# Both groups of local scores back to back, the last pair of heads in the MLP's first bank

## What was changed

On TensorE, b0 and b1 follow a0 and a1 at once, and the queries' projection comes behind both. Step b1 goes to `mlp_bank[0]`, and VectorE reads it there. TensorE's wait for VectorE's read of a0 is gone; it waits instead, ahead of b1, for the MLP of two units before. The MLP's first hidden matmuls (they write `mlp_bank[0]`) now wait for VectorE's read of b1. The order of VectorE's and ScalarE's instructions stays. Steps b0 and b1 are turned and their values multiplied in the same banks as before.

```diff
@@ VectorE
                 if a is not None:
-                    scores("b1", a, att_bank[0])
+                    scores("b1", a, mlp_bank[0])
@@ TensorE, first_gates(m)
                 pe.wait_ge(mlp_act.sem, mlp_act.at("ht", m))
+                if m.back(-1).low < UNITS:
+                    pe.wait_ge(att_dve.sem, att_dve.at("sb1", m.back(-1)))
                 if m.back(1).exists():
                     pe.wait_ge(mlp_dve.sem, mlp_dve.at("ga", m.back(1)))
                 hidden(m, mlp_bank[0], 0, HC, 4).then_inc(mlp_pe.done("g0"), 1)
@@ TensorE, body(i)
                     att_scores("a", a, att_bank[0:2])
+                    if two is not None:
+                        pe.wait_ge(mix_dve.sem, mix_dve.at("s3", two))
+                    if a.back(2).exists():
+                        pe.wait_ge(mlp_dve.sem, mlp_dve.at("ga", a.back(2)))
+                    att_scores("b", a, (att_bank[2], mlp_bank[0]))
                 if u is not None:
                     project_q(u)
-                if a is not None:
-
-                    pe.wait_ge(att_dve.sem, att_dve.at("sa0", a))
-                    if two is not None:
-                        pe.wait_ge(mix_dve.sem, mix_dve.at("s3", two))
-                    att_scores("b", a, (att_bank[2], att_bank[0]))
```

## The computation

```python
xn = _layernorm(x)                        # x: 1 x 4096 x 256
s = linear_attention_block(xn)            # 16 heads of 32, causal with decay: "mix" in the kernel
y = xn
for l in range(2):                        # local transformer, 8 heads of 64, windows of 128
    q, k, v = split(shift_token(y) @ wqkv[l])
    q, k = rotary_xpos(l2norm(q) * qs, l2norm(k) * ks)
    sim = einsum(q * 8, [k of the window before, k of this window])   # 128 x 256 a head
    y = y + softmax(masked sim) @ [v before, v own] @ wo[l]
    a, g = split(layernorm(shift_token(y)) @ w1[l] + b1[l])
    y = y + (a * gelu(g)) @ w2[l] + b2[l]
out = x + s * silu(y)
```

## The kernel as it stood

| | |
|---|---|
| time, median of 3 | 1949.95 us |
| span of the profiled execution | 1947.0 us |
| TensorE (PE) busy | 1897.5 us, 97% |
| VectorE (DVE) busy | 1734.0 us, 89% |
| ScalarE (ACT) busy | 1220.0 us, 63% |
| GpSimd (POOL) busy | 1060.6 us, 54% |
| chain that ended last | PE 63%, DVE 15%, issue 10% |

### Profiler output for the unedited kernel

The page is one execution under the profiler, slowest core; times in us unless marked ns, Lnnn a source line. Parts: engine busy times, 40 slices in busy tenths (PEclk is TensorE's granted clock), DMA queues, the critical chain, the costliest instruction groups (busy, mean ns, idle before and its releaser), DMA issues.

```text
span 1947.0 us, 49031 instructions
## 1 busy us (share of the span) xinstructions
PE 1897.5 (97%) x15178; PEld 1634.0 (84%) x15178; DVE 1734.0 (89%) x5212; ACT 1220.0 (63%) x2926; POOL 1060.6 (54%) x1004
## 2 busy tenths in 40 slices
PE   5899999999999999999999999999999999999998
PEld 3788888888888888888788888888888888888887
DVE  6999899998899998899888899999899898999896
ACT  4565665666656666656666567666566666666664
POOL 3565655655556656556454565564554554564552
PEclk9999999999999999999999999999999999999999
DMA  5001000010000000000211111111111111111101
GB/s 205 24 28 31 22 27 27 24 32 25 27 24 26 28 30 23 26 30 22 66 63 44 44 34 43 35 32 30 40 35 40 38 32 30 40 35 35 41 24 34
DMA packets 81152, 72.76 MB, mean 37 GB/s; under 512 B 13484, under 2 KB 74344, under 8 KB 81096
## 3 DMA queue, kind: packets, MB, share of 16 engines
q1 hardware_dynamic: 81096, 72.05, 12.0%
HBM read 42.64 MB, written 16.78 MB: 31 GB/s over the span
## 4 chain that ended last, share of the span: by engine, by line
PE 63%; DVE 15%; issue 10%; ACT 5%; POOL 5%; DVEq 1%; DMA 1%; SPq 0%; POOLq 0%; ACTq 0%
PE bank L1525 37%; PE bank L1530 15%; PE bank L1537 9%; PE bank L1572 2%; POOL mix_work L727 2%; DVE prob L1048 1%; DVE rot L1447 1%; POOL k_carry L723 1%; DVE mix_work L1112 1%; DVE prob L1067 1%; ACT prob L824 1%; DVE mix_work L1111 1%; DVE hid L1279 1%; ACT prob L833 1%; ACT rot L912 1%
## 5 line engine op out<-in xcount | busy, mean ns | idle before, releaser
L1525 PE MATMUL bank<-hT_n,w_s 128*128 128x128 f32 x3072 | 399.6, 280 | 1.1 <-ACT hT_n L907 0.9
L1525 PEld LDWEIGHTS bank<-hT_n,w_s 128*128 128x128 f32 x3072 | 367.0, 191 | 28.6 <-issue 21.4
L824 ACT ACTIVATE prob<-prob,row_min 128x256 f32<-128x256 f32 x512 | 256.7, 504 | 177.6 <-DVE row_min L1048 176.1
L1530 PE MATMUL bank<-wqkv_s,xT 128*128 128x512 f32 x1152 | 316.3, 410 | 5.1 <-DVE xT L1248 1.9
L663 POOL TENSOR_TENSOR inv_norm<-sq_clip,half_neg 128x8 f32<-128x8 f32 x128 | 273.3, 2136 | 52.1 <-DVE sq_clip L1310 52.0
L1530 PEld LDWEIGHTS bank<-wqkv_s,xT 128*128 128x128 f32 x1152 | 205.9, 190 | 53.3 <-DVE wqkv_s L1225 3.7
L713 POOL TENSOR_TENSOR rot_other<-raw,rot_t 128x256 f32<-128x256 f32 x256 | 197.2, 800 | 82.4 <-ACT raw L793 82.4
L1048 DVE CUSTOM_DVE_ANT_0 prob<-bank,table,inv_norm 128x256 f32<-128x256 f32 x512 | 226.3, 479 | 3.2 <-issue 2.8
L1525 PE MATMUL bank<-w_s,hid 128*128 128x256 f32 x768 | 200.0, 384 | 0.0
L1067 DVE TENSOR_SCALAR prob<-prob,row_inv 128x256 f32<-128x256 f32 x384 | 159.0, 456 | 6.8
L793 ACT ACTIVATE pT<-bank 128x512 f32<-128x512 f32 x256 | 139.9, 607 | 30.2 <-PE bank L1537 30.1
(11 more groups left out here) (180 smaller groups left out, 4314.4 us busy)
## 6 DMA issues: line engine op xcount, KB each, us to landing
k_prev<-k_carry SPq DMA_DIRECT2D x32, 224.0 KB, 2.5
x_s<-in_L_attn_x SPq DMA_DIRECT2D x32, 128.0 KB, 2.1
rot_s<-in_rotary SPq DMA_DIRECT2D x64, 64.0 KB, 2.0
rows_normalised<-xh SPq DMA_DIRECT2D x32, 128.0 KB, 1.7
y_n<-rows_normalised SPq DMA_DIRECT2D x32, 128.0 KB, 2.1
x_between_layers<-x SPq DMA_DIRECT2D x32, 128.0 KB, 1.7
s_between_passes<-s_out SPq DMA_DIRECT2D x32, 128.0 KB, 1.7
x_s<-x_between_layers SPq DMA_DIRECT2D x32, 128.0 KB, 2.1
```

The lines of the kernel that those rows point to most:

```text
L824: ins = act.activation(prob[:, h, :], prob[:, h, :], ACT.Exp, bias=row_min[:, c:c + 1], scale=-1.0, accum_out=row_sum[:, c:c + 1])
L1525: return pe.matmul(out, lhsT, rhs, start=first, stop=last)
L1530: ins = pe.matmul(out, halved(left[:, a]), halved(right[:, b]), start=first and n == 0, stop=last and n == 2)
```

## Timing with the edit

Run time stayed within half a per cent, up by 0.26%.

The changed kernel takes 1959.13 us (median of 20 runs, 1954.99 to 1961.57) against 1954.33 us for the kernel before (20 runs, 1949.18 to 1955.78): a ratio of 1.0026, interval 1.0018 to 1.0034. It is slower, by about 5 us.

A forecast was written before the change was run, and what follows sets the result against it. TensorE, busy for 97% of the span, was taken to bound the kernel. New holds less the old waits, over 16 pairs in each layer, gave 13 to 17 us, taken as 14 us: 1964 us, range 1954 to 1974 us.

The forecast's parts named there:

- The hold in the first layer: First layer: hidden matmuls wait for VectorE's read of the last pair, 0.27 us (even unit) and 0.78 us (odd).
- About a tenth of a microsecond per wait for the signal: At each new wait, signalling adds about a tenth of a microsecond, which was said to add little more.
- the even unit had swallowed part: First layer: TensorE's odd-unit delay absorbs the even unit's 0.20 + 0.27 us, leaving 0.31, at most 0.58 us a pair.
- The removed wait: Even unit: the second group of scores no longer waits 0.20 us for VectorE's read of the first.
- the other end that the forecast named: VectorE reaches the last pair early, no new wait opens: only old waits go, 16 x 0.47 = 7.5 us, time 1942 us.
- the mis-sized term: Second layer, odd unit: hidden matmuls held 0.49 us for VectorE's read, about 0.49 us a pair over 16 pairs; even units none.

## Afterwards

### Why the prediction was right in its direction and too large

**The main cause.** A pair is an odd and an even unit, that is two windows; in the odd one falls the first part of the linear attention, in the even one the second. The last pair of heads' scores moved into the bank that the MLP's hidden matmuls write, so these matmuls must wait for VectorE's read of it. In the first layer this held the odd unit's hidden matmuls back by 0.84 us (from the first scores to them 10.18 us before, 11.02 us after); 0.45 us of it stayed in each pair of units (59.43 to 59.88 us). Twelve undisturbed pairs give 5.4 us, and the kernel became slower by 0.26% (interval 0.18 to 0.34%), about 5 us, 1954.33 to 1959.13 us. With the bank moved but TensorE's old order kept, the pair was the same, 59.86 us. With the read moved ahead on VectorE the pair fell to 59.50 us, which is what the kernel before takes with VectorE in that order. With the read moved back by 1.2 us of work the kernel took 2024.28 us.

**The number.** The forecast of 1964 us was a base of 1949.95 us, the median of three runs, and 14 us. Twenty runs put the base at 1954.33 us, 4.4 us higher, so that part of the nearness of 1964 us to the measured 1959.13 us is luck: the change was forecast at 14 us, and it was 5 us. The outcome, 0.26%, lies within 0.3%, to which the forecast gave a chance of 0.16, and not in "slower by over 0.3%", which it gave 0.77.

**The hold in the first layer: right, its price partly by luck.** The forecast read it off the old timeline: VectorE's read ended 0.78 us (odd unit) and 0.27 us (even unit) after the hidden matmuls had begun. Measured, 0.84 us and a marked wait of 0.18 us. About a tenth of a microsecond per wait for the signal stood on no row; measured, the hidden matmuls began 0.06 us after the read ended (652.24 and 652.18 us). A pair was to cost 0.31 to 0.58 us after the even unit had swallowed part; it cost 0.45 us. But the even unit's stretch from its first scores to its hidden matmuls gave back only 0.18 us (12.37 to 12.19 us), a little less than the least that the forecast counted on (0.20 us). Another 0.23 us came back in the rest of the odd unit (17.79 to 17.56 us), which the forecast had not looked at.

**The removed wait: worth nothing by itself.** The forecast let the even unit's old waits (0.20 and 0.27 us) pay for part of the hold, and they did go. But a wait of 0.15 us came up in place of the first, because the second group of scores, come forward, meets VectorE's read of the decayed scores. With the hold taken away as well, by moving VectorE's read ahead, it was 0.66 us, and the even unit's stretch from first scores to hidden matmuls was 12.36 us, against 12.35 us in the kernel before with the same move. That is why back-to-back scores brought no gain even without the hold: VectorE is the late one in this unit, and TensorE only changes the place where it waits. So the other end that the forecast named, 7.5 us gained if no new wait opened, did not come either: with no hold left the first layer's pair was 59.50 us, not 0.47 us under 59.43 us.

**The second layer: the mis-sized term.** The forecast took 0.49 us for each of its 16 pairs, 8 of the 14 us. The hold came as forecast, 0.52 us (10.19 to 10.71 us). But the same unit gave it back, from 18.09 to 17.57 us, and the pair stayed at 58.99 us: the term measured nothing. The rest of that unit had waits of its own, which the forecast had not looked for, since in the timeline of matmuls they carry no mark. TensorE in the kernel before, second layer, odd unit:

```profile
1427.43 0.66 PE L1537 MATMUL bank<-table,rot 128*128 128x128 f32 x4
1428.11 0.65 PE L1537 MATMUL bank<-table,mix_work 128*128 128x128 f32 x4
1428.52 1.69 PE L1530 MATMUL bank<-wo_s,oT 128*128 128x256 f32 x12
1430.05 1.02 PE L1525 MATMUL bank<-w_s,hid 128*128 128x256 f32 x4
1431.11 0.66 PE L1537 MATMUL bank<-table,rot 128*128 128x128 f32 x4
```

and in the changed kernel:

```profile
1440.66 0.60 PE L1537 MATMUL bank<-table,rot 128*128 128x128 f32 x4
1441.10 0.60 PE L1537 MATMUL bank<-table,mix_work 128*128 128x128 f32 x4
1441.45 1.67 PE L1530 MATMUL bank<-wo_s,oT 128*128 128x256 f32 x12
1442.96 1.03 PE L1525 MATMUL bank<-w_s,hid 128*128 128x256 f32 x4
1443.82 0.62 PE L1537 MATMUL bank<-table,rot 128*128 128x128 f32 x4
```

From start to start, the first line took 0.68 us and then 0.44 us, and the fourth 1.06 us and then 0.86 us; from the first to the last line it was 3.68 us and then 3.16 us, which is the whole 0.52 us. With TensorE later, the inputs were there. The modelled end of a matmul hides such gaps; the waits of the weight loads show them. All waits for VectorE among the weight loads of this stretch, in the kernel before:

```profile
1427.43 0.42 PEld L1537 LDWEIGHTS bank<-table,rot 128*128 128x128 f32 x4 [0.18 <-DVE rot L1425]
1428.10 0.42 PEld L1537 LDWEIGHTS bank<-table,mix_work 128*128 128x128 f32 x4 [0.25 <-DVE mix_work L1435]
...
1431.10 0.42 PEld L1537 LDWEIGHTS bank<-table,rot 128*128 128x128 f32 x4 [0.43 <-DVE qT L1243]
```

and in the changed kernel:

```profile
1443.79 0.42 PEld L1537 LDWEIGHTS bank<-table,rot 128*128 128x128 f32 x4 [0.20 <-DVE qT L1243]
```

The last of these waits over the whole kernel, before and changed (us in total, times, longest):

```profile
PEld bank L1537 <- DVE qT L1243: 21.3, 63, 1.7
```

```profile
PEld bank L1537 <- DVE qT L1243: 11.8, 50, 1.6
```

With VectorE's read put back by 1.2 us of work the second layer's hold grew beyond what these gaps hold: the stretch behind the hidden matmuls stayed at 17.55 us, and the pair rose by 1.98 us. The room was used up.

**What stays open.** The start and the change of layer differ by some microseconds between executions, with a lower granted clock in different stretches (0.53 of full speed at 36 to 42 us and 0.72 at 984 to 990 us in the changed kernel). An early and a late start came with either bank (first scores at 36.77 and 40.68 us with the new bank, at 36.78 and 40.16 us with the old one, one profile each). Whether the change makes the late start more frequent, or adds time at the change of layer, was not separated. So it is the pairs that show the cause, and the whole times bear it out only in part: with the read moved ahead in both layers the kernel took 1959.44 us, no less than the changed kernel. With the earlier read in the first layer alone the median came down to 1957.07 us, 2.1 us where the pairs of its profile gave 4.45 us back.

### What to carry to other kernels

A wait that goes away is worth nothing if the engine that ended it is late by itself; ask which of its next instructions will be waited for instead. When a buffer is shared to break one dependence, compare the end of its last read with the start of its next writer in the old timeline: the difference is the new hold, and it came out within 0.1 us here. Then look in the rest of the period for gaps that a later engine would close, from start to start and in the waits of the weight loads, before multiplying a hold by the number of periods.

### What the runs showed that was not expected

Bringing the two groups of 64-row score matmuls together saved TensorE 0.40 us in the odd unit: in the second layer, from the first scores to the second of the linear attention's projections, the same 36 matmuls took 4.91 us before (1406.64 to 1411.55 us) and 4.51 us after (1419.34 to 1423.85 us). The last of these lines, before and after:

```profile
1411.55 1.56 PE L1530 MATMUL bank<-wk_s,xhT 128*128 128x512 f32 x6
```

```profile
1423.85 1.56 PE L1530 MATMUL bank<-wk_s,xhT 128*128 128x512 f32 x6
```

The order has two changes fewer between matmuls of 64 and of 128 rows, so 0.20 us each if they are the cause, which no run isolated. That the order saved it, and not the wait that went away, is shown: with the bank moved and the old order kept, that wait is gone too, and the stretch took 4.91 us again (1419.27 to 1424.18 us). The Trainium skill, TensorEngine Tiling (Array Packing), Key Properties, says that changing the tiling mode drains TensorE; the shorter stretch agrees with that and doesn't prove it. None of the 0.40 us reached the end of the pair, since VectorE's read set when the hidden matmuls could begin: with the old order and the same bank the pair was 59.86 us, with the new order 59.88 us. With no hold left, 0.21 us of it reached the hidden matmuls of the first layer's odd unit (from 10.18 to 9.97 us behind the first scores), and the rest of that unit was 0.21 us longer.
